# Two attentions in one pass: later value products, row groups that alternate where the layer changes, and masks made early

## The edit

Three things change in the attention block.

1. `pv(g, k)` now stands behind the four rounds of step k, where pv(g, k+1) stood; the products lag the scores by two steps instead of one. There are four probs buffers instead of three, indexed by the running step. `read_out(g, 0)` moves from k=2 to k=3; `read_out`, `turn_out`, `divide` and `difference` of the second half move from k=8 of group g into k=0 of group g+1. At k=4 `turn_rows` now follows pv.
2. For the steps whose units already belong to layer 1 while T is still of layer 0 (group 30 from step 6 on, and all of group 31), `two_beside` takes the place of `beside`: two T of opposite halves first, then their masks, then the two matmuls of a unit.
3. The identity, the masks and their halves are made in `weights_block`, stored to a DRAM scratch tensor by 13 DMAs, and loaded by one DMA ahead of `load(0)` in the attention block.

```diff
 # weights_block, sync
+            sp.wait_ge(masks_ready, 3)
+            sp.dma_start(masks_dram[:, 0:3], masks[:]).then_inc(masks_stored, 16)
+            for n in range(3):
+                for h in range(2):
+                    for half in range(2):
+                        of = slice(P // 2 * half, P // 2 * (half + 1))
+                        sp.dma_start(masks_dram[P // 2 * h:P // 2 * (h + 1), 3 + 2 * n + half],
+                                     masks[of, n]).then_inc(masks_stored, 16)
+            sp.wait_ge(masks_stored, 16 * 13)
...
 # weights_block, gpsimd: memset x2, tensor_copy, affine_select x2, moved here from attention_block
...
-PROBS = 3
+PROBS = 4
 LAG = 2
+SUM_ROUND = 4
...
+        def beside_second(g, s):
+
+            last = layers[1].first - 1
+            return g == last or g == last - 1 and s >= OLD_STEPS + LAG
+
+        def map_of(g, s, e):
+
+            return PAIRS * (1 - e % 2) + e // 2 if beside_second(g, s) else (e + PAIRS) % MAPS
...
 # attention_block, sync
+            sp.dma_start(masks[:], masks_dram).then_inc(masks_loaded, 16)
             load(0)
             load(1)
-            sp.wait_ge(masks_ready, 3)
-            for h in range(2):
...
+            def two_beside(step, n, unit):
+
+                for part in range(2):
+                    for j in range(PAIRS):
+                        scores_t(*step, PAIRS * n + j, part)
+                    for a in range(2):
+                        for j in range(PAIRS):
+                            future_masks(*step, PAIRS * n + j, part, a)
+                for j in range(PAIRS):
+                    beside(None, j, unit)
...
             def body(g):
                 for k in range(NS):
-                    step, old = scored_step(g, k), summed_step(g, k)
+                    step = scored_step(g, k)
                     for n in range(PER_STEP):
                         unit = unit_at(g, PER_STEP * k + n)
+                        if g and k == 0 and n == PER_STEP - 1:
+                            turn_out(g - 1, 1)
+                        if step and unit and beside_second(*step):
+                            two_beside(step, n, unit)
+                            if n == PER_STEP - 1 and SUM_ROUND < MAPS:
+                                pv(g, k)
+                            continue
                         for j in range(PAIRS):
-                            if k == NS - 1 and n == PER_STEP - 1 and j == 0:
-                                turn_out(g, 1)
+                            if PAIRS * n + j == SUM_ROUND:
+                                pv(g, k)
                             beside(step, PAIRS * n + j, unit)
+                    if SUM_ROUND == MAPS:
+                        pv(g, k)
                     if k == ROWS_STEP and g + 1 < GROUPS:
                         turn_rows(g + 1)
-                    if old:
-                        pv(*old)
                     if k == OUT0_STEP:
                         turn_out(g, 0)
...
-            pv(0, 0)
             for g in range(GROUPS):
                 body(g)
+            turn_out(GROUPS - 1, 1)
...
 # scalar
-                    if k == LAST_SUM[0]:
+                    if g and k == 0:
+                        read_out(g - 1, 1)
+                    if k == LAST_SUM[0] + 1:
                         read_out(g, 0)
-                    if k == NS - 1:
-                        read_out(g, 1)
...
 # vector
-                        if k == NS - 1 and n == PER_STEP - 1:
-                            divide(g, 1, reciprocals(g, 1))
-                            difference(g, 1)
+                        if g and k == 0 and n == PER_STEP - 1:
+                            divide(g - 1, 1, reciprocals(g - 1, 1))
+                            difference(g - 1, 1)
```

More of the change, by code:

```diff
@@ L60, in f32, with weights_block @@
     return ap.bitcast(F32)
-def weights_block(nc, ins, w0, w1, wp, ident, xin, x_loaded):
+def weights_block(nc, ins, w0, w1, wp, ident, masks_dram, xin, x_loaded):
     with ExitStack() as ctx:
@@ L78, in weights_block @@
         a = sb("a_rows", [P, KT, RK])
+        masks = sb("masks", [P, 3, P], BF16)
         woa = sb("woa_heads", [P, KT, P // D1, RK])
@@ L114, in _ @@
             pool.wait_ge(ident_ready, 1)
+            nc.gpsimd.memset(masks[:, 1], 0.0).then_inc(masks_zero, 1)
+            nc.gpsimd.memset(masks[:, 2], 0.0).then_inc(masks_zero, 1)
+            nc.gpsimd.tensor_copy(masks[:, 0], ident[:]).then_inc(masks_ready, 1)
+            pool.wait_ge(masks_zero, 2)
+            nc.gpsimd.affine_select(out=masks[:, 1], in_=masks[:, 1], compare_op=ALU.is_ge, fill=NEG,
+                                    base=0, pattern=[[-1, P]], channel_multiplier=1).then_inc(masks_ready, 1)
+            nc.gpsimd.affine_select(out=masks[:, 2], in_=masks[:, 2], compare_op=ALU.is_ge, fill=NEG,
+                                    base=0, pattern=[[1, P]], channel_multiplier=-1).then_inc(masks_ready, 1)
         @block.tensor
@@ L998, in score_masks @@
                 rows = slice(P // 2 * h, P // 2 * (h + 1))
-                left, right = (ident_h[rows, a], mask_h[rows, a]) if lay.tiles == 2 else (ident_b[:], mask_b[:])
+                left, right = (ident_h[rows, a], mask_h[rows, a]) if lay.tiles == 2 else (ident_b, mask_b)
                 mm = nc.tensor.matmul(ps_s[:, bank_s + j, to:to + P], left, right, start=False, stop=a == lay.tiles - 1)
@@ L1025, in scores_t @@
                 keys, cols = slice(jk * P, (jk + 1) * P), slice(q0, q0 + width)
-                n, m = UNITS_T * g + MAPS * s + e, map_of(e)
+                n, m = UNITS_T * g + MAPS * s + e, map_of(g, s, e)
                 if s == 0 and e == 0 and part == 0:
@@ L1077, in pv @@
                         mm = nc.tensor.matmul(ps_o[32 * m:32 * m + 32, HALF - width:HALF],
-                                              vst[:, g % 2, m % lay.kmaps, j, :], probs[:, t % PROBS, m, lo:lo + width],
+                                              vst[:, g % 2, m % lay.kmaps, j, :], probs[:, (NS * g + t) % PROBS, m, lo:lo + width],
                                               start=s in FIRST_SUM and part == 0,
@@ L1122, in exp @@
                     act.wait_ge(scored_t, n + 1)
-                    nc.scalar.activation(probs[:, s % PROBS, map_of(e)], ps_t[:, n % BANKS], ACT.Exp,
+                    nc.scalar.activation(probs[:, (NS * g + s) % PROBS, map_of(g, s, e)], ps_t[:, n % BANKS], ACT.Exp,
                                          scale=layer_of(g).scale).then_inc(exped, 1)
@@ L1140, in _ @@
                         exp(*step)
+            read_out(GROUPS - 1, 1)
         @block.vector
@@ L1261, in _ @@
                 body(g)
+            divide(GROUPS - 1, 1, reciprocals(GROUPS - 1, 1))
+            difference(GROUPS - 1, 1)
         @block.gpsimd
         def _(pool):
[L1265 to L1270, removed]
-                                    base=0, pattern=[[-1, P]], channel_multiplier=1).then_inc(masks_ready, 1)
-            nc.gpsimd.affine_select(out=future_b[:], in_=future_b[:], compare_op=ALU.is_ge, fill=NEG,
-                                    base=0, pattern=[[1, P]], channel_multiplier=-1).then_inc(masks_ready, 1)
             nc.gpsimd.memset(vst[:], 0.0).then_inc(v_zeroed, 1)
```

44 lines of the change are left out of this document (16 added, 28 removed).

## The computation

```python
# A: differential attention, 32 query heads of 16 in 2 maps, 8 key/value heads, causal, rotary
s1, s2 = q1 @ k1.T * scale + causal, q2 @ k2.T * scale + causal
aw = softmax(s1) - lam * softmax(s2)
A = (aw @ v * (1 - LAMBDA_INIT)) @ wo.T
# F: a second causal attention, 16 heads of 32, only feeds a rank-16 modulation of an MLP
attn = softmax(causal(q @ k.T / sqrt(32))) @ v @ Wo.T
mod = 0.1 * tanh(attn @ A_)
gate = silu(h @ W_in.T + mod * (h @ A_) @ B_)          # h = rmsnorm(xn) * ln2
F = xn + (gate * (h @ W_up.T)) @ W_down.T
```

## Baseline

| | us |
|---|---|
| median of 3 runs | 2460.55 |
| range of the runs | 2458.29 to 2461.34 |
| the profiled execution, its own time | 2462.22 |
| its span in the trace | 2460.4 |
| attention block, from its first DMA to its last output store | 393.8 to about 1812 |

### Its profile

The page is one execution under the profiler, slowest core; times in us unless marked ns, Lnnn a source line. Parts: engine busy times, 40 slices in busy tenths (PEclk is TensorE's granted clock), DMA queues, the critical chain, the costliest instruction groups (busy, mean ns, idle before and its releaser), DMA issues. The chain is left out here.

```text
span 2460.4 us, 42741 instructions
## 1 busy us (share of the span) xinstructions
PE 2218.1 (90%) x16776; PEld 1464.4 (60%) x16776; DVE 1500.3 (61%) x1933; ACT 1050.1 (43%) x1900; POOL 255.3 (10%) x217
## 2 busy tenths in 40 slices
PE   3798785999999999999999999999977899999999
PEld 3677664555555555554555544555556788888887
DVE  4877872777777777777777723666516433443443
ACT  3343331366666666666666623555641111110110
POOL 1533440000000000000000000000000111111111
PEclk9898887699999999999999956999989899999999
DMA  4343537033333333333333522352054000000001
GB/s 168 137 171 146 191 141 145 9 44 45 45 45 45 45 45 45 45 45 45 45 45 45 110 53 45 71 111 62 8 206 162 27 26 26 26 26 26 26 1 68
DMA packets 96584, 173.41 MB, mean 70 GB/s; under 512 B 31674, under 2 KB 44474, under 8 KB 95434
## 3 DMA queue, kind: packets, MB, share of 16 engines
q1 hardware_dynamic: 96420, 171.10, 29.0%
HBM read 108.17 MB, written 60.85 MB: 69 GB/s over the span
## 5 line engine op out<-in xcount | busy, mean ns | idle before, releaser
L1123 ACT ACTIVATE att_probs<-att_scores_t 128x512 f32<-128x512 f32 x1440 | 787.4, 600 | 567.5 <-PE att_scores_t L1050 348.3
L987 PE MATMUL att_scores<-att_k_stack,att_q_stack 48*128 48x512 f32 (+5 forms) x1920 | 729.2, 427 | 47.4 <-DMA att_future_halves<-att_future_b 25.6
L1037 PE MATMUL att_scores_t<-att_q_stack,att_k_stack 50*128 50x512 f32 (+5 forms) x1920 | 739.7, 429 | 32.9 <-ACT att_probs L1123 32.6
L1160 DVE TENSOR_REDUCE att_neg_tops<-att_scores 128x2 f32<-128x1024 f32 x480 | 567.9, 1222 | 205.7 <-PE att_scores L987 136.9
L1037 PEld LDWEIGHTS att_scores_t<-att_q_stack,att_k_stack 50*128 50x128 f32 (+1 forms) x1920 | 356.6, 191 | 327.6 <-ACT att_probs L1123 207.5
L1163 DVE TENSOR_REDUCE att_neg_tops<-att_scores 128x8 f32<-128x1024 f32 x240 | 293.3, 1225 | 207.1 <-PE att_scores L1000 203.9
L987 PEld LDWEIGHTS att_scores<-att_k_stack,att_q_stack 48*128 48x128 f32 (+1 forms) x1920 | 361.2, 194 | 91.4 <-DVE att_neg_tops L1163 28.6
L1077 PE MATMUL att_out<-att_probs,att_v_stack 128*32 128x512 f32 (+3 forms) x3840 | 396.2, 508 | 0.0
L1635 PE MATMUL ps_gate_up<-ht_all,win 128*128 128x512 f32 x1536 | 366.1, 391 | 15.9 <-DVE win L1711 15.9
L1635 PEld LDWEIGHTS ps_gate_up<-ht_all,win 128*128 128x128 f32 x1536 | 289.9, 189 | 76.5 <-issue 16.2
L1050 PE MATMUL att_scores_t<-att_future_halves,att_ident_halves 64*128 64x128 bf16 x2048 | 301.9, 225 | 0.0
(11 more groups left out here) (135 smaller groups left out, 1927.4 us busy)
## 6 DMA issues: line engine op xcount, KB each, us to landing
q_parts<-q_parts SPq DMA_DIRECT2D x48, 512.0 KB, 2.7
att_q_stack<-q_parts SPq DMA_DIRECT2D x192, 128.0 KB
k_parts<-q_parts SPq DMA_DIRECT2D x24, 512.0 KB, 3.0
att_k_stack<-k_parts SPq DMA_DIRECT2D x192, 64.0 KB
att_q_stack<-q_parts SPq DMA_DIRECT2D x24, 512.0 KB
att_k_stack<-k_parts SPq DMA_DIRECT2D x24, 512.0 KB
h_parts<-ht SPq DMA_DIRECT2D x16, 512.0 KB, 3.3
ht_all<-h_parts SPq DMA_DIRECT2D x2, 4096.0 KB, 24.2
```

The source lines that it names most:

```text
L987: mm = nc.tensor.matmul(ps_s[:, bank_s + j, to:to + width], q, k, start=True, stop=diagonal is None)
L1037: mm = nc.tensor.matmul(ps_t[:, n % BANKS, to:to + width], k, q, start=True, stop=diagonal is None)
L1123: nc.scalar.activation(probs[:, s % PROBS, map_of(e)], ps_t[:, n % BANKS], ACT.Exp, scale=layer_of(g).scale).then_inc(exped, 1)
L1160: nc.vector.tensor_reduce(tops[:, par, maps, to], ps_s[:, bank:bank + 2], AX.X, ALU.max, negate=True).then_inc(freed, 1)
```

## Timing with the edit

Run time went down by 4.0%.

The changed kernel takes 2363.70 us (median of 4 runs, 2362.70 to 2364.14); the kernel before took 2460.95 us beside it. The ratio is 0.9599, 95% interval 0.9576 to 0.9622: 4.0% faster. The forecast was 2368, own range 2355 to 2378. The profiled span is 2360.9 us, 99.5 less than before.

What follows compares the result with a forecast made beforehand. PE bounds the kernel, busy 90% of the span, at mean clock 0.54 in the layer-change stretch. 2462.2 - 65 - 15 - 1.6 - 12 = 2368.6, forecast 2368 us; own range 2355 to 2378, 80% range 2353 to 2399.

Steps and rivals of the forecast that it cites:

- Part 1: Twelve steps at the layer change, two_beside order: stretch of 116.54 us becomes 51 us at full clock, -65 us.
- T's wait: Fourth T of a new-order step waits for the first exp; 1 us added in all, S work standing between.
- the bound that has the masks pair up too: Favourable bound for the twelve layer-change steps: -68 us if the masks too pair up well.
- The bound for two T that do not overlap: Unfavourable bound for the twelve layer-change steps: 12 x 0.48 = 6 us lost, leaving -59 us.
- lone half-height work is what goes with 1.2 GHz: Reason given for full clock holding in the twelve reordered steps, drawn from the prologue staying at 0.50.
- The rule weighed in part 1: Skill's rule that a kept-busy PE runs at 2.4 GHz; by it the layer-change reordering would bring -36 us.
- The price of a change at full clock: Each change between half-height and full-height matmuls in PE's stream costs 0.43 - 0.24 = 0.19 us.
- Part 2: Value products lag two steps, turn_rows behind pv: -15 us over 30 layer-0 groups, -1.6 over 8 layer-1 groups.
- The new wait of S: S of step 5 waits for DVE's second reduction after turn_rows, giving back some 0.4 us of 0.68.
- Part 3: Start of the attention block, masks made early and loaded by one DMA: first matmul at 406.5, -12 us.
- The clock falling in the stretch (2397): Rival, chance 0.17: clock falls again in the twelve layer-change steps, gain there only -36 us, time 2397.
- That part 2 brings nothing (2383): Rival, chance 0.15: DVE hands back each tenth gained by the lagged products and turn_rows' move; time 2383.

## Review

### Why the prediction came out as it did, point by point

- **The bound.** PE alone set the stretch, and the span's difference lies where its windows said.
- **Part 1, the size.** Forecast -65, measured -68.1 in the trace, 70.9 by undoing. A plain step is 3.34 us against 1597.46 - 1594.38 = 3.08 in layer 1, +0.26 for a forecast +0.28. T's wait, for which the forecast added 1 us, is there: in the six plain steps the rows of the second pair are 0.65, 0.66, 0.94, 0.69, 0.65 and 0.66 us wide instead of 0.50, 1.25 us together, and the two T of each such pair start about 0.15 us apart or more, not within 0.02 us as forecast. The remaining 3 us lie on the favourable side of the sum, near the bound that has the masks pair up too. The bound for two T that do not overlap was 6 us; that kernel took 6.4 to 7.9 more.
- **Part 1, the reason: the step that failed.** The forecast took it that "lone half-height work is what goes with 1.2 GHz". The kernel with two T in the same half has just such work, in the same amount as before, and holds 1.00. What goes with the fall is T and S in turn, a change of height at every matmul: the kernel before and the two with that order are at 0.50 for nearly all of the stretch, and the one with it in six steps falls three times, each time behind such steps, and gets the clock back between. The order, with half as many changes, is what mattered; the forecast named that only beside its reason. By the forecast's reason the kernel with two T in the same half would have lost its clock and taken some 2400 us; it took 2371.6. That the clock held in the changed kernel as forecast is to that extent luck. That the change of height itself is the cause is not shown. The clock was also at 0.50 where T and S have one height: in the prologue, in layer 0 of the kernel before (behind a wait of 0.95 us) and twice in layer 0 with pv behind the second round (behind waits of 0.69 us). T and S in turn also put the matmuls further apart, 0.43 us from one to the next, than two T and two S do, 0.33 in the mean in the kernel with two T in the same half. No run here keeps the spacing and takes the changes away, or the other way round.
- **The rule weighed in part 1.** In the kernel before, PE was busy 116.54 us without a gap at 0.54; with another order of the same matmuls it is busy 48.30 of 48.43 us at 1.00. By the rule of the Trainium skill (TensorE: Matmul & The Clock Gate, Part 1) both would run at 2.4 GHz; the measurement decides against it here. The price of a change at full clock, forecast as 0.19 us, fits as a mean: with two T in the same half, T, T, S, S take 1390.26 - 1388.93 = 1.33 us, 0.37 more than four times 0.24, for two changes. It does not fall on the change alone: the row of two S is 0.73 us wide there, 0.33 more than the 0.40 of one, where a full-height matmul in layer 1 follows at 0.24. The Trainium skill, TensorEngine Tiling (Array Packing), Key Properties, says that another tiling mode drains the array first. The trace agrees in so far as an order with fewer changes takes less time at the same clock.
- **Part 2.** Forecast -15 and -1.6; measured -18.1 and -1.9 in the trace, 16.4 by undoing. That the lag itself is worth nothing was right as far as the time goes: without it the time is the same, although T's waits for ACT come to 18.7 us with one step of lag and to 10.2 with two. That turn_rows' place is the gain was right, and it is all of it. The new wait of S was forecast at 0.4 us and is 0.33; layer-0 groups came to 30.32 us, forecast 30.2 from a base of 30.76 read in one group. In the kernel before intervals of 30.76 and 31.04 us take turns, and in the changed kernel mostly 30.17 and 30.43, so a group gained 0.6 and not 0.5. The terms were 0.7 less by turn_rows and 0.2 more by read_out; no run shows the second, and which of the two was mis-sized by the 0.1 us stays open.
- **Part 3.** Forecast -12 with the first matmul at 406.5; measured 11.7 less, at 406.67, and 10.2 by undoing. PE waits for the load, as said. set_rows(0) came at 438.65, forecast 438. The weights block did not grow: its last operation ends at 34.77 + 1.22 = 35.99, 36.12 before.

```profile
34.77 1.22 DVE L167 TENSOR_TENSOR wp<-ps_wp,wp 128x1024 fp32r<-128x1024 f32 x1
```

- **The rivals.** The clock falling in the stretch (2397) didn't happen in the changed kernel, and it is nearer than the forecast's reason allowed: six steps in turn bring part of that loss back. That part 2 brings nothing (2383) is what the kernel with turn_rows first does, at 2385. Layer 0 kept its clock: it is 1.00 from 487.62 to 1366.96.

### What to carry to other kernels

Where matmuls of different height must share PE's stream, issue them in groups of one height, and read the granted clock of the stretch rather than PE's busy share, which was full at either level. Put independent matmuls between a reduction and the small matmul that waits for it. Don't put work inside a unit that another engine is waiting to have whole, and keep pairs that overlap starting together: moving the same matmuls by one round cost over 6% here, by both together.

### What was not expected of the hardware

- PE fully busy with matmuls of 512 columns ran at 1.2 GHz when half and full height took turns at every matmul (0.50 in the windows above), and at 2.4 GHz when they changed at every second one. The same arithmetic took 116.54 or 48.43 us. Whether the changes or the wider spacing that comes with them count is open.
- The clock follows within such a stretch in both directions: 1.00, 0.63, 0.50 in three windows of 5 us, and 1.00 again 10 us later, with PE busy in all of them.
- The overlap of two row groups seems to depend on their matmuls reaching PE together: with pv one round earlier a group took 34.67 us instead of 30.32 at an unchanged clock, 1.7 us of it as waits and 2.6 as busy time, with pairs out of step.
